# A three-stage transformer layer on eight cores: gathered tokens turned by DMA, repeated weight gathers left out, and another order of SP's queue

## The chip, the cores and the metric

The kernel runs on eight cores of one Trainium2 chip, all with the same program. A core takes one half of one of four sequences (4096 of 8192 tokens); keys and values of the other half it computes a second time, so no core waits for another. The metric is the device time of the slowest core in microseconds (us). The kernel before took 2478.2 us, the median of three runs (2470.72, 2478.2 and 2480.0).

## The reference

```python
x = L0_attn_x                                  # [4, 8192, 1024]
xn = _layernorm(x)
s = _L0_attn_ref(xn, ...)                      # linear attention, then an MLP of 4096
g = _silu(_L0_ffn_ref(xn, ...))                # mixture of experts
x = x + s * g

# attention part, 16 heads of 64
h = layer_norm(x, norm1_g, norm1_b)
q, k, v = split(einsum('bnc,oc->bno', h, qkv_w))
q = elu(q) + 1;  k = elu(k) + 1
kv = einsum('bhnd,bhne->bhde', k, v);  ksum = sum(k, axis=tokens)
z = 1 / (einsum('bhnd,bhd->bhn', q, ksum) + 1e-6)
x = x + proj(einsum('bhnd,bhde->bhne', q, kv) * z[..., None]) + proj_b
x = x + fc2(gelu(fc1(layer_norm(x, norm2_g, norm2_b))))

# experts: 16 routed (top 2, hidden 256), 2 shared (hidden 512)
weights, indices = top_k(softmax(flat @ router_w), 2)
weights = weights / (sum(weights) + 1e-9)
out = sum_shared((silu(x @ wg_s) * (x @ wu_s)) @ wd_s)
out = out + sum_e comb[:, e] * ((silu(x @ wg_r[e]) * (x @ wu_r[e])) @ wd_r[e])
```

## The kernel before

A core goes through four stages. Every engine has its own program, written out by hand, and they meet in semaphores; no scheduler reorders anything.

**Keys and values** (0 to about 597 us). 64 tiles of 128 tokens are normalized, turned on TensorE and multiplied with the key and value weights. The routing is computed beside it: each token's two experts, and for each of 79 slots of 128 tokens (`NJ`) the number of the expert (`widx`) and the list of its tokens (`tidS`). An expert's tokens fill consecutive slots; slots that no expert needs are given to expert 15. `kvblk`, line 991, is the last work of VectorE in this stage, and TensorE and GpSimd both wait for it (`a_kvb`).

**Routed and shared experts** (about 603 to 1290 us). `walk_m`, line 83, interleaves 96 units of the shared experts (64 of gate and up, 32 of down, 16 matmuls of 512 columns each) with 79 routed steps: three units first, then 6 units to 5 steps. A routed step `m_step(s)` on TensorE turns the gathered tokens of step s+1 (8 transposes through PSUM bank 0, line 436), turns the hidden of step s-1 (line 558), multiplies step s with its gate and up weights (line 565) and step s-1 with its down weights (line 534, `r_down`). VectorE copies the turned tokens from PSUM to `xsT` (line 1002). GpSimd issues for each step two gathers, of the 128 tokens into `xsR` (256 KB, line 1360) and of the expert's weights into `wt` (1.5 MB, line 1352). Three buffers each of `wt` and `xsR` go round; `load_w(s)` waits for the down matmuls of step s-3 (`r_d`), and the token gather of step s+1 stands behind it in GpSimd's order and in its DMA queue. SP's queue stores the result of a step (`ys_dr`, line 348) and that of a shared down unit (`sh_dr`, line 343). Near the end GpSimd loads the query weights `wq_b`, and the stage ends with them.

**Query stage** (about 1305 to 1567 us). Queries, the attention output, its projection and the residual, 32 tiles of 128 tokens (index i). SP's queue does in each turn i: load `xnB` of tile i+2 (line 363), store `y1B` of tile i (line 385), store `h2B` of tile i (line 387), each behind a wait. GpSimd turns `xnB` into `xpB`, VectorE adds the projection to it (line 1091) and ScalarE normalizes the sum (line 1299). After tile 7, SP issues one transpose by DMA of the first four tiles of `h2_dr` (line 374). It also loads the weights of the next stage into space that falls free (`xnT` from `fc1T`, `fc2q`).

**MLP** (about 1567 us to the end). fc1, gelu and fc2 in 8 groups of 512 tokens; the experts' results are gathered back and the output is written.

## Time and profile before

| what | value |
|---|---|
| runs, median of three | 2478.2 us |
| profiled execution | 2458.41 us |
| its span, slowest core (core 6) | 2456.9 us |
| other cores | 2432.7 to 2456.4 us |
| TensorE busy | 2269.2 us, 92% |
| VectorE, ScalarE, GpSimd busy | 44%, 34%, 19% |
| mean DMA rate | 160 GB/s |

The profile tells of one execution, on its slowest core. A busy share over the whole span says that TensorE is the busiest engine, and not what a change in one stage is worth; for that the rows below look at stretches of the span.

### The profile page before, as it was taken

How to read it: one execution, taken by the hardware profiler on the slowest of the kernel's cores; microseconds unless marked ns; L12 is line 12 of the kernel's file. 1: busy time of each engine (PE TensorE's matmuls, PEld its weight loads, DVE VectorE, ACT ScalarE, POOL GpSimd, SP SyncE). 2: the span in 40 equal slices, each digit the busy share in tenths (PEclk: the TensorE clock that was granted, in tenths of full speed). 3: DMA queues.
4: the chain of work that ended last, by engine and by line, in shares of the span. 5: the costliest groups of instructions: out<-in, count | busy, mean ns of one | idle time of the engine just before them, and what ended most of it. 6: DMA issues, size and time to landing. Idle time of an engine off the chain costs nothing.

```text
span 2456.9 us, 35681 instructions; the slowest of 8 cores (2432.7 to 2456.9 us)
## 1 busy us (share of the span) xinstructions
PE 2269.2 (92%) x11808; PEld 1081.3 (44%) x12039; DVE 1074.7 (44%) x1750; ACT 832.4 (34%) x1311; POOL 462.8 (19%) x426
## 2 busy tenths in 40 slices
PE   3999978998798999998887999799999999999998
PEld 1555534554344444444433444344444444444443
DVE  3566657886233222322226777232415051432414
ACT  1555534554122222322215777323131312223130
POOL 0000000001233323332334666101001010101000
PEclk9999989999899999999998999899999999999999
DMA  8799935833887877877895666932314141322312
GB/s 167 129 178 155 178 79 104 152 100 81 241 279 254 290 253 253 268 262 250 260 245 125 189 182 182 236 95 90 112 61 150 39 154 53 119 82 90 114 58 103
DMA packets 133458, 394.00 MB, mean 160 GB/s; under 512 B 45280, under 2 KB 45408, under 8 KB 121376
## 3 DMA queue, kind: packets, MB, share of 16 engines
q0 software_dynamic: 37472, 218.42, 36.6%
q1 hardware_dynamic: 95808, 173.28, 21.5%
q8 instruction: 103, 1.69, 0.3%
q14 instruction: 75, 0.61, 0.1%
HBM read 360.49 MB, written 104.60 MB: 189 GB/s over the span
## 4 chain that ended last, share of the span: by engine, by line
PE 80%; DMA 10%; issue 4%; DVE 3%; POOL 1%; ACT 1%; DVEq 0%; POOLq 0%; ACTq 0%; SPq 0%
PE ps L725 18%; PE ps L708 18%; PE ps L443 17%; PE ps L431 11%; DMA xsR<-xn_dr,tidS 7%; PE ps L565 4%; PE ps L680 4%; PE ps L436 2%; PE ps L534 2%; PE ps L609 2%; DMA wk_b<-wkT 1%; PE ps L469 1%; DMA xnB<-xn_dr 1%; DMA wq_b<-wqT 1%; POOL xnT L1369 1%
## 5 line engine op out<-in xcount | busy, mean ns | idle before, releaser
L708 PE MATMUL ps<-h2T,xnT 128*128 128x512 bf16 x2006 | 443.6, 381 | 9.6 <-ACT gel L1318 7.4
L725 PE MATMUL ps<-fc2q,gel 128*128 128x512 bf16 x2008 | 441.2, 379 | 2.1
L708 PEld LDWEIGHTS ps<-h2T,xnT 128*128 128x128 bf16 x2048 | 200.9, 98 | 251.2 <-issue 11.2
L725 PEld LDWEIGHTS ps<-fc2q,gel 128*128 128x128 bf16 x2048 | 200.4, 98 | 241.6
L1318 ACT ACTIVATE gel<-ps,cf_s 128x512 bf16<-128x512 f32 x256 | 175.6, 687 | 310.0 <-PE ps L708 310.0
L1447 POOL DMA_INDIRECT ygD<-ys_dr,posi x64 | 70.7, 1104 | 787.9 <-DVE tD L1135 737.4
L1141 DVE SCALAR_TENSOR_TENSOR tD<-sD,tD 128x1024 f32<-128x1024 f32 x32 | 39.2, 1226 | 369.0 <-ACT sD L1323 366.0
L1352 POOL DMA_INDIRECT wt<-wt_dr,widx x79 | 74.3, 941 | 426.2 <-PE ps L534 410.7
L1323 ACT ACTIVATE sD<-tD 128x1024 f32<-128x1024 f32 x32 | 33.7, 1054 | 356.4 <-DVE tD L1135 356.4
L565 PE MATMUL ps<-wt,xsT 128*128 128x512 bf16 x605 | 151.8, 395 | 2.0 <-issue 0.6
L1234 ACT ACTIVATE sgR<-ps 128x256 bf16<-128x256 f32 x79 | 30.3, 384 | 355.4 <-PE ps L565 355.4
L771 DVE SCALAR_TENSOR_TENSOR uA<-ps,r_t,bkb 128x1024 f32<-128x1024 f32 x64 | 82.1, 1284 | 140.1 <-PE ps L443 139.9
L1046 DVE TENSOR_TENSOR midC<-siC,ps 128x512 bf16<-128x512 bf16 x64 | 44.0, 688 | 222.9 <-PE ps L431 130.5
L680 PE MATMUL ps<-kvp,fqn 128*128 128x512 bf16 x502 | 123.6, 390 | 9.5 <-DVE y1B L1091 9.0
L431 PE MATMUL ps<-xnT,wsg 128*128 128x512 bf16 x502 | 124.8, 392 | 6.8 <-DVE kvblk L991 6.1
L431 PE MATMUL ps<-xnT,wq_b 128*128 128x512 bf16 x501 | 121.2, 383 | 9.5 <-issue 9.1
L443 PE MATMUL ps<-wv_b,xnT 128*128 128x512 bf16 x496 | 117.2, 385 | 6.7 <-DVE wv_b L960 4.6
L443 PE MATMUL ps<-wk_b,xnT 128*128 128x512 bf16 x498 | 116.1, 383 | 6.9 <-DVE wk_b L952 4.6
L609 PE MATMUL ps<-wsd,midC 128*128 128x512 bf16 x499 | 114.2, 379 | 8.8 <-DVE midC L1046 8.1
L443 PE MATMUL ps<-wk_b,xoT 128*128 128x512 bf16 x503 | 117.5, 385 | 4.9 <-DVE cuA L847 3.2
L431 PE MATMUL ps<-xnT,wsu 128*128 128x512 bf16 x503 | 120.1, 379 | 0.4
L1144 DVE TENSOR_TENSOR sD<-yD,ps 128x1024 f32<-128x1024 f32 x32 | 39.1, 1221 | 179.5 <-PE ps L725 179.5
(178 smaller groups left out, 2964.1 us busy)
## 6 DMA issues: line engine op xcount, KB each, us to landing
xA<-x SPq DMA_DIRECT2D x64, 512.0 KB, 6.8
wt_dr<-wr POOLq DMA_DIRECT2D x16, 1536.0 KB, 20.0
ys_dr<-ysR SPq DMA_DIRECT2D x79, 256.0 KB
y_dr<-y1B SPq DMA_DIRECT2D x32, 512.0 KB, 4.4
yD<-y_dr SPq DMA_DIRECT2D x32, 512.0 KB, 3.5
xD<-x SPq DMA_DIRECT2D x32, 512.0 KB
out<-xD SPq DMA_DIRECT2D x32, 512.0 KB, 2.6
xn_dr<-xtok SPq DMA_DIRECT2D x32, 256.0 KB, 7.2
```

What stands on the lines that cost most here:

```text
L431: last = t.matmul(out, lhs(c), rhs(c), start=c == 0, stop=c == NCH - 1)
L436: last = t.transpose(pbf(bank)[:, c * 128:(c + 1) * 128], src.ap()[:, c * 128:(c + 1) * 128], ident)
L443: last = t.matmul(pf(bank + h), lhs(c), rhs3[:, c, h * 512:(h + 1) * 512], start=c == 0, stop=c == NCH - 1)
L565: last = t.matmul(pf(2), xsT[s % 2].ap()[:, c * 128:(c + 1) * 128], wt[s % 3].ap()[:, c * 512:(c + 1) * 512], start=c == 0, stop=c == NCH - 1)
L609: last = t.matmul(pf(6 + h), midC.ap()[:, f * 512 + k * 128: f * 512 + (k + 1) * 128], wsd3[:, f, h * 512:(h + 1) * 512], start=f == 0, st ...
L680: last = t.matmul(pf(5 + n % 3), _t3(fqn[g % 2].ap(), 512)[:, c, k * 128:(k + 1) * 128], kvp3[:, c, h * 512:(h + 1) * 512], start=c == 0, ...
L708: last = t.matmul(pf(o % 4), fc13[:, c, o * 128:(o + 1) * 128], _t3(h2T.ap(), 512)[:, c, :], start=c == 0, stop=c == NCH - 1)
L725: last = t.matmul(pf(bank + h), gel.ap()[:, o * 512 + k * 128: o * 512 + (k + 1) * 128], fc2q[o // 8].ap()[:, (o % 8) * 1024 + h * 512: (o ...
L771: v.scalar_tensor_tensor(uA.ap(), pf(0, 1024), r1_t.ap()[:, i:i + 1], bkb1.ap(), op0=ALU.mult, op1=ALU.add).then_inc(a_u1, 1)
L1318: s.activation(gel.ap()[:, o * 512:(o + 1) * 512], pf(o % 4), AF.Gelu, bias=cc("f1b", o)).then_inc(d_gl, 1)
L1352: g.indirect_dma_start(out=wt[s % 3].ap(), out_offset=None, in_=wt_dr, in_offset=bass.IndirectOffsetOnAxis(ap=widx.ap()[:, s:s + 1], axis= ...
L1447: g.indirect_dma_start(out=ygD[k].ap(), out_offset=None, in_=ys_dr, in_offset=bass.IndirectOffsetOnAxis(ap=posi.ap()[:, i:i + 1], axis=0)) ...
```

## The change

It has five parts. In the routed stage, the gathered tokens are no longer turned by TensorE and copied by VectorE: SP issues a DMA transpose from `xsR` to `xsT` (`turn_xs`), two steps ahead; `xsR` has two buffers now and `xsT` three, and the token gather of step s waits for the turn of step s-2. The index of the weight gather gets 16*128 added where a slot's expert is that of the slot three before, whose weights lie in the same buffer; the gather has a bound of 2047, so that rows above it are not transferred. The first gathers wait for the places they overwrite and no longer for `kvblk`, and TensorE waits for `kvblk` only ahead of the first write to bank 7. In the query stage, SP stores `h2B` of tile i-1 where it stored that of tile i, and the first transpose of `h2_dr` becomes four of one tile each.

```diff
...
@@ -198,8 +198,8 @@
     wt = [Z.alloc(f"wt{i}", [128, 6144], BF16) for i in range(3)]
-    xsR = [Z.alloc(f"xsR{i}", [128, D], BF16) for i in range(3)]
-    xsT = [Z.alloc(f"xsT{i}", [128, D], BF16) for i in range(2)]
+    xsR = [Z.alloc(f"xsR{i}", [128, D], BF16) for i in range(2)]
+    xsT = [Z.alloc(f"xsT{i}", [128, D], BF16) for i in range(3)]
     hR = [Z.alloc(f"hR{i}", [128, 256], BF16) for i in range(2)]
...
@@ -342,12 +342,24 @@
+        def turn_xs(s):
+            e.wait_ge(r_xs[s % 2], 16 * (s // 2 + 1))
+            if s >= 3:
+                e.wait_ge(r_gu, s - 2)
+            e.dma_start(out=_t3(xsT[s % 3].ap(), 128), in_=xsR[s % 2].ap(),
+                        transpose=True).then_inc(r_tr[s % 3], 16)
         def m_step(s):
+            if s + 2 < NJ:
+                turn_xs(s + 2)
             if s >= 2:
+        turn_xs(0)
+        turn_xs(1)
         walk_m(m_unit, m_step, no_fold)
@@ -364,15 +376,23 @@
-            if g:
-                e.wait_ge(d_f1, 32 * g)
-            else:
-                for k in range(2):
-                    e.wait_ge(r_yst[k], 16 * ((NJ + 1 - k) // 2))
+            e.wait_ge(d_f1, 32 * g)
             for k in range(4):
                         transpose=True).then_inc(d_h2, 16)
+        def load_h2_first(k):
+            if k == 0:
+                for j in range(2):
+                    e.wait_ge(r_yst[j], 16 * ((NJ + 1 - j) // 2))
+            e.wait_ge(b_hst[k], 16)
+            e.dma_start(out=_t3(h2T.ap(), 512)[:, :, k * 128:(k + 1) * 128],
+                        in_=tok_rows(h2_dr, k), transpose=True).then_inc(d_h2q, 16)
+        def store_h2(i):
+            e.wait_ge(b_h2, i + 1)
+            e.dma_start(out=tok_rows(h2_dr, i), in_=h2B[i % 4].ap()).then_inc(b_hst[i % 4], 16)
@@ -383,10 +403,11 @@
             e.dma_start(out=tok_rows(y1_dr, i), in_=y1B[i % 3].ap()).then_inc(b_yst[i % 3], 16)
-            e.wait_ge(b_h2, i + 1)
-            e.dma_start(out=tok_rows(h2_dr, i), in_=h2B[i % 4].ap()).then_inc(b_hst[i % 4], 16)
-            if i == 7:
-                load_h2(0)
+            if i:
+                store_h2(i - 1)
+            if 8 <= i < 12:
+                load_h2_first(i - 8)
+        store_h2(NO - 1)
@@ -537,17 +558,7 @@
-        def r_tr(s):
-            t.wait_ge(r_xs[s % 3], 16 * (s // 3 + 1))
-            if s:
-                t.wait_ge(r_te, s)
-            transpose8(0, xsR[s % 3]).then_inc(r_trd, 1)
         def m_step(s):
-            if s == 0:
-                r_tr(0)
-            if s + 1 < NJ:
-                r_tr(s + 1)
             if s:
@@ -559,10 +570,10 @@
             if s < NJ:
-                t.wait_ge(r_te, s + 1)
+                t.wait_ge(r_tr[s % 3], 16 * (s // 3 + 1))
                 t.wait_ge(r_w[s % 3], 16 * (s // 3 + 1))
                 for c in range(NCH):
-                    last = t.matmul(pf(2), xsT[s % 2].ap()[:, c * 128:(c + 1) * 128],
+                    last = t.matmul(pf(2), xsT[s % 3].ap()[:, c * 128:(c + 1) * 128],
                                     wt[s % 3].ap()[:, c * 512:(c + 1) * 512],
@@ -579,6 +590,8 @@
             if f == 0:
+                if g == 0:
+                    t.wait_ge(a_kvb, 1)
                 t.wait_ge(c_dg, g + 1)
@@ -646,7 +659,6 @@
         t.wait_ge(a_vev, NA)
-        t.wait_ge(a_kvb, 1)
         walk_m(m_unit, m_step, m_fold)
...
@@ -863,13 +874,19 @@
         def route_widx():
             e3 = e80.ap().rearrange("p (j e) -> p j e", e=16)
             own.then(v.tensor_reduce(sm[:, 320:400], e3, axis=AX.X, op=ALU.add))
-            own.then(v.tensor_scalar(sm[:, 320:400], sm[:, 320:400], 15.0, 128.0,
-                                     op0=ALU.min, op1=ALU.mult))
-            own.mark(v.tensor_scalar(widx.ap(), sm[:, 320:400], cc("iop"), None, op0=ALU.add))
+            own.then(v.tensor_scalar(sm[:, 320:400], sm[:, 320:400], 15.0, None, op0=ALU.min))
+            own.then(v.tensor_tensor(e80.ap()[:, 0:77], sm[:, 323:400], sm[:, 320:397],
+                                     op=ALU.is_equal))
+            own.then(v.scalar_tensor_tensor(sm[:, 323:400], e80.ap()[:, 0:77], 16.0,
+                                            sm[:, 323:400], op0=ALU.mult, op1=ALU.add))
+            own.mark(v.tensor_scalar(widx.ap(), sm[:, 320:400], 128.0, cc("iop"),
+                                     op0=ALU.mult, op1=ALU.add))
@@ -995,12 +1012,6 @@
-        def r_evict(s):
-            v.wait_ge(r_trd, s + 1)
-            if s >= 2:
-                v.wait_ge(r_gu, s - 1)
-            v.tensor_copy(xsT[s % 2].ap(), pbf(0)).then_inc(r_te, 1)
         def r_hid(s):
...
@@ -1106,7 +1113,10 @@
         def scale_h2(g):
-            v.wait_ge(d_h2, 16 * (g + 1))
+            if g:
+                v.wait_ge(d_h2, 16 * g)
+            else:
+                v.wait_ge(d_h2q, 64)
             h3 = _t3(h2T.ap(), 512)
@@ -1346,21 +1356,23 @@
+        last_row = g.to_reg(2047)
         def load_w(s):
                 out=wt[s % 3].ap(), out_offset=None, in_=wt_dr,
-                in_offset=bass.IndirectOffsetOnAxis(ap=widx.ap()[:, s:s + 1], axis=0)
-                ).then_inc(r_w[s % 3], 16)
+                in_offset=bass.IndirectOffsetOnAxis(ap=widx.ap()[:, s:s + 1], axis=0),
+                bounds_check=last_row, oob_is_err=False).then_inc(r_w[s % 3], 16)
         def load_xs(s):
-            if s >= 3:
-                g.wait_ge(r_trd, s - 2)
+            if s >= 2:
+                g.wait_ge(r_tr[(s - 2) % 3], 16 * ((s - 2) // 3 + 1))
             g.indirect_dma_start(
-                out=xsR[s % 3].ap(), out_offset=None, in_=xn_dr,
+                out=xsR[s % 2].ap(), out_offset=None, in_=xn_dr,
                 in_offset=bass.IndirectOffsetOnAxis(ap=tidS.ap()[:, s:s + 1], axis=0)
-                ).then_inc(r_xs[s % 3], 16)
+                ).then_inc(r_xs[s % 2], 16)
@@ -1369,11 +1381,17 @@
-        g.wait_ge(a_kvb, 1)
+        g.wait_ge(a_k, NA)
+        load_w(0)
         g.wait_ge(t_tid, 1)
-        for s in range(3):
-            load_xs(s)
-            load_w(s)
+        g.wait_ge(a_nm, NA)
+        load_xs(0)
+        g.wait_ge(a_v, NA)
+        load_w(1)
+        load_xs(1)
+        g.wait_ge(a_u1, NA)
+        load_w(2)
+        load_xs(2)
         n = 0
```

TensorE, one step of the routed stage with the shared unit ahead of it, before (`wsg`, `wsu`: shared gate and up; `hR`: hidden; `wt` with `xsT`: routed gate and up; `wt` with `hTR`: routed down):

```order
L431 MATMUL ps<-xnT,wsg 128x512 x8
L431 MATMUL ps<-xnT,wsu 128x512 x8
L436 MATMUL ps<-cb_s,xsR_110 128x128 x8
L558 MATMUL ps<-cb_s,hR_116 128x128 x2
L565 MATMUL ps<-wt_109,xsT_113 128x512 x8
L534 MATMUL ps<-wt_108,hTR_118 128x512 x4
```

and now:

```order
L452 MATMUL ps<-xnT,wsg 128x512 x8
L452 MATMUL ps<-xnT,wsu 128x512 x8
L569 MATMUL ps<-cb_s,hR_116 128x128 x2
L576 MATMUL ps<-wt_109,xsT_114 128x512 x8
L555 MATMUL ps<-wt_108,hTR_118 128x512 x4
```

The eight transposes of `xsR` are gone from each step; all else stands as it stood.

SP's queue at the start of the routed stage, before:

```order
L348 DMA ys_dr<-ysR_119 128x1024
L348 DMA ys_dr<-ysR_120 128x1024
L348 DMA ys_dr<-ysR_119 128x1024
L343 DMA sh_dr<-shC_124 128x1024
L348 DMA ys_dr<-ysR_120 128x1024
```

and now:

```order
L350 DMA_TRANSPOSE xsT_112<-xsR_111 128x8x128
L350 DMA_TRANSPOSE xsT_113<-xsR_110 128x8x128
L358 DMA ys_dr<-ysR_119 128x1024
L350 DMA_TRANSPOSE xsT_114<-xsR_111 128x8x128
L358 DMA ys_dr<-ysR_120 128x1024
L350 DMA_TRANSPOSE xsT_112<-xsR_110 128x8x128
L358 DMA ys_dr<-ysR_119 128x1024
L343 DMA sh_dr<-shC_124 128x1024
```

Three turns (steps 0 to 2) stand ahead of these rows, which begin with those of steps 3 and 4. The store of the result of step s now stands behind the turn of step s+4, and the stores of the shared units stand between turns too.

SP's queue in the query stage, from tile 16 on before and at the same place now:

```order
L385 DMA y_dr<-y1B_159 128x1024
L387 DMA h_dr<-h2B_152 128x1024
L363 DMA xnB_151<-xn_dr 128x1024
L385 DMA y_dr<-y1B_160 128x1024
L387 DMA h_dr<-h2B_153 128x1024
L363 DMA xnB_150<-xn_dr 128x1024
```


```order
L405 DMA y_dr<-y1B_159 128x1024
L395 DMA h_dr<-h2B_155 128x1024
L375 DMA xnB_151<-xn_dr 128x1024
L405 DMA y_dr<-y1B_160 128x1024
L395 DMA h_dr<-h2B_152 128x1024
L375 DMA xnB_150<-xn_dr 128x1024
```

The store of `h2B` that stands behind a load of `xnB` and a store of `y1B` is now that of one tile earlier.

## Rows read from the trace of the kernel before

**Rows 1.** Windows: stretch, busy of PE, PEld, DVE, ACT, POOL, clock, DMA share, GB/s.

```profile
603.00:1290.00 687.00, 613.13 (x3297) 293.96 (x3360) 199.59 (x398) 164.80 (x246) 225.34 (x224) 0.96 0.80 259
1510.00:1560.00 50.00, 40.83 (x165) 17.21 (x167) 31.20 (x57) 23.83 (x45) 21.92 (x15) 0.90 0.84 218
1560.00:1575.00 15.00, 7.65 (x25) 2.73 (x23) 3.03 (x6) 6.42 (x10) 4.02 (x4) 0.66 0.88 190
```

**Rows 2.** Waits of PE, 603 to 1290 us: total us, times, longest.

```profile
PE ps L436 <- DMA xsR<-xn_dr,tidS: 39.5, 24, 10.6
PE ps L534 <- DVE hTR L1015: 13.0, 6, 2.5
```

**Rows 3.** Timeline, 709 to 725 us, PE and POOL: start, took, instruction, idle before.

```profile
709.75 0.61 PE L436 MATMUL ps<-cb_s,xsR 128*128 128x128 bf16 x8
...
710.20 0.28 PE L558 MATMUL ps<-cb_s,hR 128*128 128x128 bf16 x2
...
712.04 1.03 PE L534 MATMUL ps<-wt,hTR 128*128 128x512 bf16 x4
...
712.90 1.89 PE L431 MATMUL ps<-xnT,wsg 128*128 128x512 bf16 x8
...
713.83 0.94 POOL L1352 DMA_INDIRECT wt<-wt_dr,widx  x1 [7.86 <-PE ps L534]
...
715.07 0.95 POOL L1360 DMA_INDIRECT xsR<-xn_dr,tidS  x1 [0.30 <-issue]
...
716.36 0.61 PE L436 MATMUL ps<-cb_s,xsR 128*128 128x128 bf16 x8
...
724.45 0.61 PE L436 MATMUL ps<-cb_s,xsR 128*128 128x128 bf16 x8 [1.33 <-DMA xsR<-xn_dr,tidS]
```

**Rows 4.** Line 1002 on DVE: count, duration min/median/max in ns.

```profile
L1002 DVE COPY xsT<-ps x79: 680/683/693, 616.2 to 1275.9; 128x1024 bf16<-128x1024 bf16 x79
```

**Rows 5.** Chain of waits, longest pieces: start, us, what.

```profile
642.33 22.72 DMA xsR<-xn_dr,tidS
...
1272.82 21.07 DMA wq_b<-wqT
```

**Rows 6.** DMA queues, 603 to 1290 us: packets, MB, share of 16 engines.

```profile
q0 software_dynamic: 19535, 148.71, 68.1%
```

**Rows 7.** Tile h2T on SP: issue time in ns, and from issue to landing in us.

```profile
L374 SPq DMA_TRANSPOSE h2T<-h_dr x8: 3754/3977/6651, 1393.9 to 2284.4; - x8
...
DMA to landing us min/median/max: 6.0/6.0/8.7
```

**Rows 8.** Windows again, within the transpose issued at 2284.4 us.

```profile
2286.00:2288.00 2.00, 2.00 (x11) 0.90 (x10) 1.11 (x1) 0.00 (x0) 0.00 (x0) 1.00 1.24 267
```

**Rows 9.** Timeline around the start of the routed stage.

```profile
596.97 0.24 DVE L909 SCALAR_TENSOR_TENSOR tidS<-ps,tidF 128x80 int32<-128x80 f32 x1
...
602.57 1.87 PE L431 MATMUL ps<-xnT,wsg 128*128 128x512 bf16 x4 [6.06 <-DVE kvblk L991]
...
603.11 1.04 POOL L1360 DMA_INDIRECT xsR<-xn_dr,tidS  x1 [37.65 <-DVE kvblk L991]
```

**Rows 10.** Timeline around the end of the query stage, SP, POOL and PE.

```profile
1529.72 0.34 SPq L387 DMA_DIRECT2D h_dr<-h2B  x1
1530.15 0.39 SPq L363 DMA_DIRECT2D xnB<-xn_dr  x1
...
1533.64 8.75 PE L680 MATMUL ps<-kvp,fqn 128*128 128x512 bf16 x31 [3.94 <-DVE y1B L1091]
...
1538.96 0.34 SPq L387 DMA_DIRECT2D h_dr<-h2B  x1
1539.39 0.41 SPq L363 DMA_DIRECT2D xnB<-xn_dr  x1
...
1542.26 2.12 POOL L1411 TENSOR_TENSOR xpB<-xnB,pjb_s 128x1024 f32<-128x1024 bf16 x1 [9.78 <-DMA xnB<-xn_dr]
...
1569.97 10.25 PE L708 MATMUL ps<-h2T,xnT 128*128 128x512 bf16 x34 [7.35 <-ACT gel L1318]
```

More of the change, by code:

```diff
@@ L277, in build_core @@
     r_w = [sem(f"r_w{i}") for i in range(3)]
[L278 to L279 removed]
+    r_xs = [sem(f"r_xs{i}") for i in range(2)]
+    r_tr = [sem(f"r_tr{i}") for i in range(3)]; r_gu = sem("r_gu"); r_si = sem("r_si")
     r_h = sem("r_h"); r_ht = sem("r_ht"); r_he = sem("r_he"); r_d = sem("r_d")
```

9 lines of the change are left out of this document (1 added, 8 removed).

## The prediction

> **What bounds the kernel now.** I read the windows first. From 603 to 1290 us TensorE is busy for 613 of 687 us, at a granted clock of 0.96, and the 16 DMA engines are busy for 0.80 of the time; in the two stretches after 1510 us the clock falls to 0.90 and 0.66 and TensorE sits idle for 9.2 and 7.4 us [rows 1]. TensorE is thus what the routed stage lasts for, with 74 us of gaps in it and DMA engines not far from full. Then the waits in that stage: 39.5 us in 24 waits end when a gather of tokens lands, the longest 10.6 us, and 13.0 us in 6 waits when VectorE has copied the turned hidden [rows 2]. The timeline shows how a gather comes too late: the down matmuls of a step are over at 712.90, GpSimd issues the next weights at 713.83 and the tokens behind them at 715.07, and TensorE stands still for 1.33 us until the tokens have landed, at about 724.4 [rows 3]. So three things can be won there: TensorE's own transposes, the waits, and what the clock loses after them. In the other two places that the change touches, the chain of waits and the timelines show a DMA in the chain [rows 5, 9, 10].
>
> **The routed stage, TensorE's own work.** From the first of eight transposes to the next instruction 0.45 us pass (709.75 to 710.20) [rows 3]. All 79 groups go: 79 x 0.45 = **35.6 us**, all on the engine that bounds the stage. VectorE loses 79 copies of 0.683 us [rows 4]; it isn't full, but a copy stands ahead of that of the hidden, on which TensorE waits six times. I count 6 x 0.68 = **4 us** of the 13.0 us [rows 2, 4]; the bounds are 0 and 13.
>
> **The gathers left out.** Routing the reference's own inputs gives each core 70 to 73 slots in use, four or five to an expert, and on every core 48 slots whose weights have to be fetched and 31 whose weights lie in the buffer already. The weight gathers are 79 x 1.573 = 124.3 MB of the 148.7 MB of their queue, whose packets fill 68.1% of 16 engines over 687 us, or 468 us [rows 6]. By bytes that is 391 us, 4.95 us for each, so 31 fewer free 153 us of DMA time. Inside a transpose of 1 MB, 267 GB/s move at a share of 1.24 [rows 8], so one of 256 KB (0.262 MB) fills the engines for 0.262/0.267 x 1.24 = 1.22 us, and 79 turns for 96 us. The engines' work goes from 0.80 x 687 = 550 us [rows 1] to 550 - 153 + 96 = 493 us. They don't become the bound by this sum.
>
> **Which waits are left.** A missing gather helps only its own slot: three of an expert's four or five slots still fetch, and each gather may only start when the down matmuls of three steps before are done. In the tightest place (one shared unit between steps, so in three windows of five) TensorE needs, from the end of those to its use of the weights, two units of 3.46 us (712.90 to 716.36), a step of 1.84 + 0.86 us (710.20 to 712.04 to 712.90) and the two turns of the hidden in the next, 0.1 us: 9.7 us in all [rows 3]. The weights are issued after 0.93 us; weights and tokens together landed 10.6 us after that (713.83 to 724.4) [rows 3]. The tokens are a seventh of the bytes and were issued 1.24 us later, so the weights alone are there 8 to 9.5 us after their issue, 8.9 to 10.4 us in the window of 9.7. I take 0.7 us of wait in 27 tight windows (0.6 of the 45 fetching slots after the first three): 18 us. The bounds are 0 and 27 x 1.5 = 40 us.
>
> The turn adds a wait chain of its own. The tokens of step s+2 land some 11 us after the end of step s-1's routed part, the turn starts, and TensorE needs it at 3 units and 2 steps = 15.9 us or more. That leaves 4.9 us. A transpose of four times the bytes took 3.75 to 6.65 us to issue and 6.0 to 8.7 us to land [rows 7]; a quarter of the issue and the same 2 us behind it make 3 us alone (bounds 2 and 8.7). Alone it fits, but beside the next weights it may not. Behind a turn that waits for its tokens, SP's queue holds the stores of results and of shared units; ScalarE can't overwrite `ysR` before its store has landed, and its next silu and TensorE's next down matmuls wait behind that. For these two I take 10 us; the bounds are 0 and, at 1.5 us in 76 steps, 114 us. The longest wait, 10.6 us, is behind the load of `kvp` from 641 us on, where the chain has 22.72 us from issue to landing [rows 2, 5]; that load stands where it stood, and I keep 8 us. So 39.5 us of waits become 18 + 10 + 8 = 36 us, **3.5 us** won. The clock of 0.96 costs about 0.04 x 613 = 25 us [rows 1]; shorter gaps give back **3 us** of it, between 0 and 15.
>
> What speaks against the change in the Trainium skill is a table, VectorE: DVE Perf Modes, section "The three transpose paths": a 128x128 block of bf16 takes 390 ns on TensorE and 1309 ns through the DMA's crossbar, and it advises TensorE where PSUM will do. By that figure a turn of eight blocks would take an estimated 10.5 us, more than a step. The trace of the transpose that it has, 32 such blocks in 6.0 us, disagrees, and its eight on TensorE take 0.45 us [rows 3, 7].
>
> **The ends of the stage.** `tidS` is there at 597.2 us, but the first gather starts at 603.11 and TensorE at 602.57, after 6.06 us of wait for `kvblk` [rows 9]. Now TensorE does its first eight gate matmuls in that time, and then waits for VectorE again, for `kvblk` and the four pairs behind it that the next instruction reads: **1.5 us** won (bounds 0 and 3.5, the eight at half clock). The gathers come 6 us earlier, where three units (10 us) cover them anyway. At the other end `wq_b` takes 21.07 us to land [rows 5] with 1.5 MB of weights ahead of it; those are gone (slots 72 to 78 repeat expert 15): by the 4.95 us above, **4 us** (bounds 0 and 6.7, which is all that TensorE waits for it).
>
> **The end of the query stage.** The load of `xnB` at 1530.15 stands right behind a store of `h2B` at 1529.72, and so does that at 1539.39 behind one at 1538.96; the tile of the first is added at 1542.26 after 9.78 us of wait, while `fc1T` and `fc2q` load. TensorE waits 3.94 us there, and 7.35 us at 1569.97 for ScalarE, which has to normalize the last tile first [rows 10]. Idle time and lost clock from 1510 to 1575 sum to 9.2 + 7.4 + 0.10 x 41 + 0.34 x 7.7 = 23 us [rows 1]. Now each `h2B` store is one tile older and waits for nothing, so a load goes some 4 us earlier, the first even ahead of the big loads. Two tiles gain 4 us each and one gets out of their traffic, which was worth some 6 us of 9.78: **14 us** (bounds 3 and 20). The four small transposes issue for 1 us each where one issued for 6.65 us, in a stretch without waits of TensorE: nothing.
>
> **The sum.** 35.6 + 4 + 3.5 + 3 + 1.5 + 4 + 14 = 65.6 us, and I take 66. The profiled execution of 2458.4 us becomes 2392 us. The median of the runs is 19.8 us above it; kept as it is, that makes 2478.2 - 66 = **2412 us**.
>
> **The rivals.** A, the waits vanish: weights and turns land in their windows, as the lower bounds allow. Then the 36 us fall to the 8 behind `kvp` and the clock gives back 15 us: 28 + 12 = 40 us more, 2372 us. For it speaks that the DMA engines have less to do; against it that a window has only 0.3 us above the middle of its range.
>
> B, SP's queue becomes the chain: every turn waits for tokens, a store waits for the turn, and ScalarE and TensorE for the store. This needs only the order of the queue and the 4.9 us above. At 1 us in each of 76 steps in place of my 10 us it gives 2412 + 66 = 2478 us, no change; it decides from 0.87 us a step on. Against it: a step with weights left out frees its queue, and nearly half of the period's stores have a step of slack. The skill's DMA: Bandwidth & Descriptors, section "Queues, rings and completion order", says that each DMA engine takes turns between queues packet by packet; by that a turn would sit between the large pieces of a weight gather until that is over, and I see no row that shows how it does.
>
> C, the slower one: a turn from SBUF to SBUF costs far more than a quarter of the one from memory. No row shows one; the dearest near it is the whole 1 MB, 4 x 1.22 = 4.9 us of all engines for each turn. Then the engines have 550 - 153 + 79 x 4.9 = 784 us of work, the stage lasts at least that long, 97 us more than now, and with the 20 us of the other places the kernel takes 2478 + 97 - 20 = 2555 us. It decides from (687 + 20 - 397) / 79 = 3.9 us a turn. Against it speaks that the same pieces move either way.
>
> D, a weight gather above the bound still moves its bytes: 550 + 96 = 646 us of DMA work in a stage of some 640 us, so that waits grow by about 35 us, and 2447 us. For it speaks only that the trace has no such gather.
>
> **How the numbers follow.** The forecast has 0.52, A 0.23, B 0.11, C 0.06, D 0.08. The likeliest one's own range, from its bounds, is 2385 to 2445 us. The range of 2366 to 2470 us takes in A and D and leaves out C and the worse half of B. A measurement of this kernel can tell about 0.5%, 12 us. Faster by more: forecast, A, D and a small part of B, 0.86. Within it: most of B, 0.06. Slower: C and the rest of B, 0.08.
>
> **What would show it.** In the changed kernel: no transposes of `xsR` on TensorE; 31 of 79 weight gathers without packets, the queue's bytes from 148.7 to about 100 MB; in the routed stage TensorE waiting for `wt` for some 18 us, for `xsT` and `ysR` together for 10; the stage's clock at or above 0.96; transposes that land in about 3 us; near 1530 us `xnB` loads ahead of `h2B` stores, and fc1 some 14 us earlier behind the last projection. The prediction is wrong if TensorE waits more than 1 us a step for turns or stores, if a turn keeps the engines for more than 3.9 us, or if the tail of the query stage is held by the traffic of `fc2q` and not by the order.

## The result: slower, 2518 us

| | before | after |
|---|---|---|
| runs, median of four | 2479.1 us | 2517.9 us |
| the same without the longer executions | 2478.2 us | 2516.7 us |
| profiled execution, slowest core | 2456.9 us | 2515.2 us |
| all cores | 2432.7 to 2456.9 us | 2449.3 to 2515.2 us |
| ratio after / before, 95% interval | | 1.0166 [1.0134, 1.0198] |

Forecast were 2412 us, in a range of 2366 to 2470 us; the kernel became slower by about 41 us. (Now and then an execution of any of these kernels is some per cent longer, with the cores of one half of the chip at a lower clock; the ratios, and the medians from here on, are made without those.)

To see where the time went I divide the span of every core in four: up to the first matmul of the shared gate weights, from there to the last copy into `ysR` (the routed stage), from there to the first query matmul, and from there to the first fc2 matmul. What follows takes 836.0 us in every kernel but one (e11 below, 836.7). All are worked out from the traces, as means over eight cores, in us:

| kernel | start | routed stage | gap | query stage | end |
|---|---|---|---|---|---|
| before | 601.1 | 680.8 | 13.1 | 315.4 | 2446.3 |
| after | 596.1 | 733.0 | 6.4 | 312.3 | 2483.8 |

Three of the four places are shorter: the start by 5.0 us, the gap (the wait for `wq_b`) by 6.7, the query stage by 3.1. The routed stage is 52.2 us longer. Two things have to be kept in mind with this table. The shorter start is mostly a wait that has moved: TensorE does its first eight matmuls early and then stands still for 6.6 us, now inside the routed stage (the last line of the waits below). Counted from the end of `kvblk`, its second shared unit starts 7.0 us later in after and 6.1 us later before. And every row is one execution: that of before ends 9 us sooner on the mean of its cores than its others (2446.3 us against 2450.1 to 2458.3), and a kernel whose routed stage is that of before (e7 below) shows 686.6 us there. Differences of 6 to 9 us are not clear by themselves.

In the routed stage the busy sums of the profile look like this; the columns are those of [rows 1], for the stretch of its first row, on the slowest core of after:

```profile
603.00:1290.00 687.00, 537.46 (x2415) 236.01 (x2465) 137.83 (x302) 143.47 (x223) 204.73 (x199) 0.91 0.78 204
```

TensorE was busy for 613 of these 687 us, and is for 537 now; the granted clock has gone from 0.96 to 0.91, and the DMA engines move 204 GB/s in place of 259 while being busy for almost the same share. On the mean of the eight cores the clock of this stage, from the second shared unit on, goes from 0.977 to 0.925. The bytes themselves went down as the diff says. The queues from 603 to 1350 us (packets, MB, share of 16 engines), beside [rows 6]:

```profile
q0 software_dynamic: 19530, 98.66, 45.5%
q1 hardware_dynamic: 97974, 47.89, 31.5%
```

The waits of after from 603 to 1350 us (engine, line, releaser: total us, times, longest):

```profile
POOL wt L1364 <- PE ps L555: 355.0, 70, 14.5
ACT ysR L1250 <- DMA ys_dr<-ysR: 253.0, 39, 22.4
...
DVE midC L1053 <- ACT siC L1264: 199.7, 22, 23.0
...
POOL xsR L1372 <- DMA xsT<-xsR: 113.0, 22, 16.0
...
PE ps L622 <- DVE midC L1053: 44.1, 8, 19.4
...
PE ps L576 <- DMA xsT<-xsR: 38.1, 11, 11.5
PE ps L555 <- DVE hTR L1026: 33.8, 14, 5.4
PE ps L576 <- DMA wt<-wt_dr,widx: 14.9, 2, 14.6
...
PE ps L599 <- DVE dgC L1041: 6.6, 1, 6.6
```

No wait of TensorE names `xsR` any more [rows 2], and none of it is for a store. But read from the top: ScalarE waits 253 us until a store of `ysR` has landed, VectorE 200 us for the silu of ScalarE, TensorE 44 and 34 us for VectorE, and 38 us for the turn itself. GpSimd can't issue the next gather of tokens for 113 us because a turn hasn't landed. And SP's own queue:

```profile
SPq L347 <- DMA xsR<-xn_dr,tidS: 398.4, 63, 22.5
```

63 of 79 turns made SP wait for their tokens, 398 us in all, with a store behind each. The chain of waits has the result (start, us, what; four pieces of many):

```profile
635.22 8.76 DMA xsR<-xn_dr,tidS
645.55 22.46 DMA ys_dr<-ysR
...
1094.95 23.12 DMA ys_dr<-ysR
...
1336.64 15.63 DMA xsT<-xsR
```

A store of 256 KB takes 23 us there. What happens in such a place is best seen in the timeline of after around it (start, us, instruction, idle time before and what ended it):

```profile
1093.41 1.00 POOL L1364 DMA_INDIRECT wt<-wt_dr,widx  x1 [7.58 <-PE ps L555]
1093.58 1.25 SPq L350 DMA_TRANSPOSE xsT<-xsR  x1
...
1094.95 0.50 SPq L358 DMA_DIRECT2D ys_dr<-ysR  x1
...
1099.57 1.00 POOL L1364 DMA_INDIRECT wt<-wt_dr,widx  x1 [3.75 <-PE ps L555]
...
1116.54 0.95 POOL L1372 DMA_INDIRECT xsR<-xn_dr,tidS  x1 [15.96 <-DMA xsT<-xsR]
1117.00 1.01 PE L576 MATMUL ps<-wt,xsT 128*128 128x512 bf16 x2 [14.64 <-DMA wt<-wt_dr,widx]
1118.03 1.24 SPq L350 DMA_TRANSPOSE xsT<-xsR  x1
1118.15 1.02 ACT L1250 ACTIVATE ysR<-ps 128x1024 bf16<-128x1024 f32 x1 [19.69 <-DMA ys_dr<-ysR]
```

A gather of weights (1093.41) and a turn (1093.58) are issued within 0.2 us. The turn lands at about 1116.5, the gather at about 1117.0, and the store that was issued behind the turn (1094.95) at about 1118.1: some 23 us for each of them. TensorE stands still for 14.64 us. The windows of the same place:

```profile
1093.00:1097.00 4.00, 4.00 (x22) 1.87 (x21) 0.74 (x2) 1.51 (x2) 1.95 (x2) 1.00 1.33 142
1097.00:1100.00 3.00, 3.00 (x16) 1.35 (x14) 0.57 (x2) 0.38 (x1) 0.43 (x1) 1.00 1.09 33
1100.00:1104.00 4.00, 2.35 (x13) 1.00 (x11) 0.00 (x0) 0.00 (x0) 0.58 (x1) 1.00 1.47 113
1104.00:1108.00 4.00, 0.00 (x0) 0.00 (x0) 0.00 (x0) 0.00 (x0) 0.00 (x0) 0.90 0.61 122
1108.00:1112.00 4.00, 0.00 (x0) 0.00 (x0) 0.00 (x0) 0.00 (x0) 0.00 (x0) 0.50 0.40 120
1112.00:1116.00 4.00, 0.00 (x0) 0.00 (x0) 0.00 (x0) 0.00 (x0) 0.00 (x0) 0.50 0.32 129
```

Over these 23 us the engines move 113 GB/s; inside the transpose of `h2T`, undisturbed, they moved 267 [rows 8]. The view books a piece (a single DMA packet) with the window in which it starts, so the shares have to be read with the records of the pieces. Laid over the time in which they ran, the pieces hold 0.88, 1.17, 1.04, 1.03, 0.75 and 0.36 of 16 engines in the six windows. The engines are thus not idle from 1104 on; some of them are held by single pieces. Six pieces of 12 KB of weights, which take 0.46 us in the median, start between 1101.4 and 1101.7 and last 6.3 to 11.3 us; the last of them is over at 1113.0. The clock is at 1.00 up to where TensorE stops (about 1102.4), at 0.90 in the window from 1104 and at 0.50, the lower of its two levels, 1.2 GHz, in the next.

### The profile page after: what moved, and what is told of

Its sections match the earlier page's. It is cut to its first block, busy times and chain, and to the rows that moved or that the text cites. A ratio compares the mean times of both kernels' runs of the same rounds, so it can differ in the third digit from the quotient of the medians.

```text
span 2515.2 us, 34281 instructions; the slowest of 8 cores (2449.3 to 2515.2 us)
## 1 busy us (share of the span) xinstructions
PE 2255.5 (90%) x11187; PEld 1049.4 (42%) x11407; DVE 1016.1 (40%) x1673; ACT 827.3 (33%) x1311; POOL 467.6 (19%) x426
## 4 chain that ended last, share of the span: by engine, by line
PE 74%; DMA 14%; issue 5%; DVE 4%; SPq 1%; ACT 1%; POOL 1%; DVEq 0%; ACTq 0%; POOLq 0%
PE ps L736 17%; PE ps L719 17%; PE ps L464 17%; PE ps L452 9%; DMA ys_dr<-ysR 6%; DMA xsR<-xn_dr,tidS 5%; PE ps L692 4%; PE ps L576 3%; PE ps L622 3%; PE ps L555 2%; DMA wk_b<-wkT 1%; PE ps L457 1%; PE ps L490 1%; SPq L350 1%; DMA xsT<-xsR 1%
## 5 line engine op out<-in xcount | busy, mean ns | idle before, releaser
L576 PE MATMUL ps<-wt,xsT 128*128 128x512 bf16 x617 | 157.3, 397 | 64.3 <-DMA xsT<-xsR 47.8
L1053 DVE TENSOR_TENSOR midC<-siC,ps 128x512 bf16<-128x512 bf16 x64 | 44.0, 688 | 357.7 <-ACT siC L1264 199.7
L1250 ACT ACTIVATE ysR<-ps 128x1024 bf16<-128x1024 f32 x79 | 80.9, 1024 | 310.2 <-DMA ys_dr<-ysR 267.7
L622 PE MATMUL ps<-wsd,midC 128*128 128x512 bf16 x503 | 123.5, 399 | 44.6 <-DVE midC L1053 44.1
L1364 POOL DMA_INDIRECT wt<-wt_dr,widx x79 | 79.4, 1006 | 410.2 <-PE ps L555 355.0
L1333 ACT ACTIVATE sD<-tD 128x1024 f32<-128x1024 f32 x32 | 33.7, 1055 | 356.4 <-DVE tD L1145 356.4
L555 PE MATMUL ps<-wt,hTR 128*128 128x512 bf16 x310 | 85.6, 398 | 37.6 <-DVE hTR L1026 33.8
## 6 DMA issues: line engine op xcount, KB each, us to landing
wt_dr<-wr POOLq DMA_DIRECT2D x16, 1536.0 KB, 19.4
```

The source lines that it names most:

```text
L555: last = t.matmul(pf(4 + h), hTR[s % 2].ap()[:, m * 128:(m + 1) * 128], wt[s % 3].ap()[:, 4096 + m * 1024 + h * 512: 4096 + m * 1024 + (h ...
L576: last = t.matmul(pf(2), xsT[s % 3].ap()[:, c * 128:(c + 1) * 128], wt[s % 3].ap()[:, c * 512:(c + 1) * 512], start=c == 0, stop=c == NCH - 1)
L622: last = t.matmul(pf(6 + h), midC.ap()[:, f * 512 + k * 128: f * 512 + (k + 1) * 128], wsd3[:, f, h * 512:(h + 1) * 512], start=f == 0, st ...
L1250: s.activation(ysR[n % 2].ap(), pf(4, 1024), AF.Copy).then_inc(r_ye, 1)
L1364: g.indirect_dma_start(out=wt[s % 3].ap(), out_offset=None, in_=wt_dr, in_offset=bass.IndirectOffsetOnAxis(ap=widx.ap()[:, s:s + 1], axis= ...
```

## The experiments

Two theories stood after this. **Store**: a turn waits for its tokens in SP's queue, and the stores behind it block ScalarE (the prediction's rival B). **Collision**: a turn and a gather of weights slow each other down in the DMA engines, so that the turn itself is late. The stages of all runs, as means over eight cores:

| kernel | runs, median | ratio | start | routed | gap | query |
|---|---|---|---|---|---|---|
| e1, turn on TensorE | 2432.4 | 0.9853 | 597.1 | 667.7 | 6.5 | 313.2 |
| e2, store first | 2472.8 | 1.0003 | 596.2 | 704.4 | 6.0 | 312.8 |
| e3, ScalarE stores | 2539.0 | 1.0229 | 595.0 | 746.5 | 6.0 | 312.3 |
| e4, no weights | 2381.5, one run | | 597.1 | 619.7 | 6.4 | 313.5 |
| e5, all gathers | 2593.6 | 1.0487 | 596.7 | 821.1 | 6.0 | 313.7 |
| e6, never at once | 2687.3 | 1.0871 | 597.1 | 911.8 | 19.4 | 312.8 |
| e7, query order only | 2471.0, two runs | | 603.5 | 686.6 | 11.0 | 312.8 |
| e8, e1 and late transposes | 2411.9 | 0.9764 | 596.5 | 647.7 | 7.6 | 312.9 |
| e9, e1, no weights | 2434.3, one run | | 602.9 | 648.6 | 6.6 | 313.5 |
| e10, late transposes only | 2446.8 | 0.9906 | 602.5 | 669.0 | 15.1 | 315.6 |
| e11, skip only | 2440.3, two runs | | 607.5 | 662.0 | 6.2 | 315.0 |
| e12, all that helps | 2387.5 | 0.9672 | 595.1 | 638.4 | 6.9 | 300.0 |

In e9 and e11 two cores reach the routed stage at 623 to 626 us; that lengthens the start there, and nothing behind it. The profiled execution of e2 took 2504.3 us, more than its median; its waits below are read from cores 0 to 3, which ended 35 us sooner than the others.

### e1: everything but the turn

The tokens are turned on TensorE and copied by VectorE as before; the rest of the change stays.

```diff
+        def r_tr(s):
+            t.wait_ge(r_xs[s % 3], 16 * (s // 3 + 1))
+            if s:
+                t.wait_ge(r_te, s)
+            transpose8(0, xsR[s % 3]).then_inc(r_trd, 1)
```

> The kernel before with three of the change's parts (weight gathers left out, first gathers by their places, SP's order in the query stage), and the tokens still turned by TensorE. Theory Q (the turn by DMA and its place in SP's queue cost the time): this kernel is faster than before by the other parts alone, about 2450 us (14 us in the query stage, 5 at the ends of the routed stage, 5 to 15 of its waits for gathers). Rival R (one of the other three parts is what makes the changed kernel slow): as slow as the changed kernel, 2500 us or more.

It took 2432.4 us, a ratio of 0.9853 [0.9828, 0.9878] to before. The other parts of the change are therefore good for some 36 us, and the turn by DMA costs more than twice that: 2516.7 - 2432.4 = 84 us, and 733.0 - 667.7 = 65.3 us of routed stage in the mean of the cores (the slowest core is the one with the most trouble). TensorE still waits for tokens [rows 2], on the slowest core as long as this, and on the mean of the cores 24.4 us in place of 39.9:

```profile
PE ps L445 <- DMA xsR<-xn_dr,tidS: 33.7, 20, 11.7
```

### e2: the store of a result ahead of the turn

```diff
         def m_step(s):
-            if s + 2 < NJ:
-                turn_xs(s + 2)
             if s >= 2:
                 e.wait_ge(r_ye, s - 1)
                 e.dma_start(out=tok_rows(ys_dr, s - 2), in_=ysR[s % 2].ap())...
+            if s + 2 < NJ:
+                turn_xs(s + 2)
```

> The changed kernel, but in each step SP issues the store of a result ahead of the turn and not behind it. Theory Q1 (stores that stand behind turns in SP's queue hold ScalarE, which waited 268 us for them, and through it VectorE and TensorE): ScalarE's waits for stores fall under 50 us and the time to about 2430 us. Rival Q2 (the turn itself lands too late beside a weight gather and TensorE waits for it whatever stands around it): about as slow as the changed kernel, 2500 us, with 50 us or more of waits for xsT.

2472.8 us, 1.0003 [0.9969, 1.0037]: no change against before, 44 us less than after and 40 us more than e1. Waits of TensorE and of ScalarE, 603 to 1350 us, on core 1:

```profile
PE ps L576 <- DMA xsT<-xsR: 98.0, 16, 18.6
...
ACT ysR L1250 <- DMA ys_dr<-ysR: 5.1, 3, 2.1
```

ScalarE's long waits for stores are gone, and with them VectorE's. What is left on TensorE is the wait for the turn itself: 81 us on the mean of the eight cores, and 41 in after (core 1 is the highest of the four, the others have 51 to 67). What had been waiting behind the store now waits for the turn. On cores 0 to 3 the routed stage lasts 689.4 us, of after 736.5, of e1 670.0; on all eight it is 704.4, 733.0 and 667.7. So Store is right about the way in which the delay spreads, and about half of the 84 us; it leaves 40 us over e1 that it can't explain. Neither of the two expected times (2430, or 2500 and more) came out.

### e3: ScalarE's own queue stores

```diff
...
             s.activation(ysR[n % 2].ap(), ...).then_inc(r_ye, 1)
+            s.wait_ge(r_ye, n + 1)
+            s.dma_start(out=tok_rows(ys_dr, n), in_=ysR[n % 2].ap()).then_inc(r_yst[n % 2], 16)
```

SP's stores of `ysR` are taken out; those of the shared units stay between its turns.

> The changed kernel with the stores of results issued by ScalarE, right behind the copy, in a queue without turns. Theory Q1: no wait of ScalarE for a store is left, TensorE waits only for weights and turns, about 2420 us, or 2430 if ScalarE's own wait ahead of the issue costs some. Rival Q2: no gain beyond 10 us on the changed kernel.

2539.0 us, 1.0229 [1.0133, 1.0325]: slower than e2, and not, as expected, like it. ScalarE doesn't wait for stores here either, and TensorE waits for turns longer still, 119 us on the mean of the cores. On the slowest one:

```profile
PE ps L569 <- DMA xsT<-xsR: 137.9, 16, 18.8
```

More transfers run beside a turn when the stores have a queue of their own, but whether that is the reason was not tried. It is left open.

### e4: no gathers of weights

Here the last operand makes every comparison true, so that from the fourth slot on no weights are transferred; the routed matmuls use those of the first three slots. All instructions stay.

```diff
-            own.then(v.tensor_tensor(e80.ap()[:, 0:77], sm[:, 323:400], sm[:, 320:397],
+            own.then(v.tensor_tensor(e80.ap()[:, 0:77], sm[:, 323:400], sm[:, 323:400],
```

> The changed kernel with all weight gathers from the fourth slot on left out (the index of every slot is put above the bound, so most slots compute with another expert's weights). Theory Q3 (a turn is slow only because it shares the DMA engines with a weight gather): every turn outside the loads of kvp and wq_b lands as the fast ones did, some 2.3 us after its issue, ScalarE's waits for stores all but vanish and the routed stage lasts about 600 us, 2400 us or less in all. Rival (the turns hold the queue by themselves): the waits for stores stay above 150 us and the time above 2480 us.

2381.5 us in one run; the routed stage lasts 619.7 us, 113 us less than after, though the order in SP's queue is that of after. Its waits on the turn, and what the turns take to land (us, min, median, max):

```profile
PE ps L576 <- DMA xsT<-xsR: 13.9, 3, 10.0
...
L350 SPq DMA_TRANSPOSE xsT<-xsR x79: 1232/1239/2080, 602.8 to 1199.9; - x79
...
DMA to landing us min/median/max: 3.0/3.1/16.6
```

A turn takes 3.1 us, and fits. (The one of 16.6 us, and most of the waits for turns, belong to the last turn, which starts within 2 us of the load of `wq_b`.) SP's order by itself does little harm (ScalarE waits 46 us for stores, in place of 253). That is Collision's case, and the stage is 20 us longer than the 600 us expected.

### e5: all 79 gathers made

The instruction that adds 16 to the expert's number of a repeated slot (16*128 to its index) is left out, the rest is as after.

```diff
-            own.then(v.scalar_tensor_tensor(sm[:, 323:400], e80.ap()[:, 0:77], 16.0,
-                                            sm[:, 323:400], op0=ALU.mult, op1=ALU.add))
```

> The changed kernel with all 79 weight gathers made (the index is not raised; the bound stays). Theory C (a turn is slow where it meets a weight gather in the DMA engines): 79 gathers meet nearly every turn where 48 met some 35 of 79, so the routed stage grows by 31/48 of what the turns cost it now, 65 us against the first experiment: some 40 us more than the changed kernel, about 2560 us, and few turns land within 3 us. Rival (turns are late for a reason of their own, such as the wait for their tokens, and the weights only fill idle engines): within 10 us of the changed kernel.

2593.6 us, 1.0487 [1.0438, 1.0535]: 77 us more than after, where 40 were expected. With 3, 48 and 79 gathers (e4, after, e5) the routed stage lasts 620, 733 and 821 us: 2.5 us for each gather from e4 to after, 2.8 us from after to e5. With the turn on TensorE the 45 gathers between cost 667.7 - 648.6 = 19 us in all (e1 and e9), 0.4 us each, and 31 more 18.8 us (before and e11). The turns of e5:

```profile
DMA to landing us min/median/max: 3.0/7.8/26.7
```

The same instruction on the same bytes, and the median goes from 3.1 us beside no gather to 7.8 us where, by the packets (below), 54 to 65 of 79 turns have one beside them.

### e6: gathers and turns one after the other

```diff
         def load_w(s):
             if s >= 3:
                 g.wait_ge(r_d, s - 2)
+                g.wait_ge(r_tr[s % 3], 16 * (s // 3 + 1))
```

The gather of slot s now waits until the turn of step s has landed, so no turn is under way when it starts.

> The changed kernel, but the weight gather of a step is issued only when the turn of that step has landed, so that the two never share the DMA engines. Theory C: turns outside the loads of kvp and wq_b land 2.6 us after their issue as they do alone, TensorE's waits for xsT and ScalarE's for stores go, and the waits move to the weights, which now stand in a row behind tokens and turn: a cycle of 10 to 14 us for each of 45 fetching steps, 2480 to 2560 us in all. Rival (some turns are slow by themselves): turns of 10 us and more remain, 6 or more to a core, and so do the waits for xsT.

2687.3 us, 1.0871 [1.0833, 1.0910], the slowest of all and far above the 2480 to 2560 us expected, and yet its turns are quick:

```profile
DMA to landing us min/median/max: 3.0/3.1/11.7
...
POOL wt L1365 <- DMA xsT<-xsR: 505.7, 58, 21.8
PE ps L576 <- DMA wt<-wt_dr,widx: 175.9, 40, 17.1
...
ACT ysR L1250 <- DMA ys_dr<-ysR: 98.2, 28, 13.6
```

It shows both halves of the dilemma. Kept apart, the turns are as quick as in e4, with 48 gathers in the kernel: it is not the number of bytes in a step that makes a turn slow, but being under way at the same time. And the time that this takes isn't there: GpSimd waits 506 us for turns, and TensorE 176 us for weights. ScalarE's waits for stores didn't go either, as had been expected, since the stores still stand behind turns that wait for their tokens.

### e4, e6 and after by their packets

In the records of the single DMA packets I took, for each turn of six cores of after (those on which all 48 gathers are recorded), the time from its issue to the end of its last piece of 256 bytes, and whether a piece of a gather of weights was moving while those of the turn were. It is 2.6 us in the median on each of the six cores where none was (40 to 46 turns a core), and 6.9 to 8.5 us, 7.2 to 8.4 us in the mean and at most 19.0 to 20.3 us where one was (33 to 39 turns). In e4 and in e6 77 of 79 were clear. Among the clear turns one is slow on each core: the last, which starts some 2 us or less behind the load of `wq_b` (2 MB) and takes 10.4 to 15.1 us in after and 8.7 to 17.4 us on the same cores of e4, where no weights move. So it is not something special to the gather; a large plain load beside a turn does it too.

Weights come in pieces of 12 KB that take 0.46 us in the median. On cores 0 to 3, 8, 1, 17 and 0 of them take over 4 us in after, the longest 11.3 us, and each of these has pieces of a turn moving in its time; before, and in e1, e4 and e6 to e12, none on any core takes so long. So an engine now and then stands over one piece, only where the two meet, and a transfer is over when the last of its pieces is. These long pieces are not the whole of it: core 3 has none, and its routed stage is still 55 us longer than that of the same core in e1. Nor do they order the cores: core 2, with the most, is the slowest (2515.2 us), but core 7, with 11, is the fastest (2449.3 us). What in the engine makes it stand isn't shown by any row here.

### e9: e1 without weights

e1 with the edit of e4, so that here too no weights are transferred from the fourth slot on: the price of TensorE's turn with no traffic in the way.

> The first experiment (tokens turned by TensorE) with all weight gathers from the fourth slot on left out, so that the two ways of turning stand against each other without traffic of weights (most slots compute with another expert's weights). The prediction counted 35.6 us for the transposes and 4 us for VectorE's copies, so against the fourth experiment (2380 us span, routed stage 620 us on the mean of the cores) this one should take 35 to 40 us more: a routed stage of 655 to 660 us. Rival (the turn by DMA costs the stage something even then, by waits behind turns): less than 20 us between the two.

The routed stage lasts 648.6 us, against 619.7 of e4. Freed from the gathers, the turn by DMA does win 28.9 us, between the 35 to 40 expected and the rival's 20. The prediction's 35.6 and 4 us stand on this; it is 10.7 us less. The clock is a part of that: on the mean of the cores it is 0.976 in e4 and 0.987 in e9, by an estimate some 6 us of TensorE's work in the stage. What makes the rest isn't shown.

### e7 and e11: the query order and the skip alone

Before, with SP's order in the query stage only:

```diff
-            e.wait_ge(b_h2, i + 1)
-            e.dma_start(out=tok_rows(h2_dr, i), in_=h2B[i % 4].ap())...
+            if i:
+                store_h2(i - 1)
+            if 8 <= i < 12:
+                load_h2_first(i - 8)
```

> The kernel before with the new order of SP's queue in the query stage alone. My prediction said 14 us faster; the stage's length in the first experiment says 2 us (313 against 315 us, mean of the cores). Theory T (the last loads of xnB wait for the traffic of fc1T and fc2q, wherever SP issues them): 0 to 5 us faster, with a load of xnB still waited for by GpSimd for 10 us or more. Rival: 10 us or more faster.

It took 2465.6 and 2476.4 us, where before took 2466.1 to 2475.2 beside it: no gain that two executions can show, and not the 10 us of the rival. The stage itself lasts 312.8 us in place of 315.4. Counted from the first query matmul, on the mean of the cores, the last load of `xnB` is issued at 235.4 us in place of 240.7, but lands at 252.0 in place of 253.9. From the tile `xnB` on SP, issue to landing, before, and then e7:

```profile
DMA to landing us min/median/max: 2.6/4.4/14.6
```

```profile
DMA to landing us min/median/max: 2.9/4.3/17.5
```

And before with the skip of repeated gathers only:

```diff
+                bounds_check=last_row, oob_is_err=False).then_inc(r_w[s % 3], 16)
```

> The kernel before with the 31 repeated weight gathers left out, alone. The stages of the first experiment say 13 us in the routed stage (of which the first gathers' places can be a part) and 7 us ahead of the query stage, where wq_b lands sooner: about 2458 us. Rival (left-out gathers matter only beside turns by DMA): within 8 us of the kernel before.

It took 2448.9 and 2431.7 us, where before took 2464.7 to 2474.0 beside it: some 26 us less, without an interval. The routed stage is 662.0 us in place of 680.8, and the gap 6.2 in place of 13.1. The skip is where e1 has its gain; that e1's routed stage is only 13.1 us shorter is the wait of 6.6 us that has moved into it. TensorE's waits for tokens are 23.5 us on the mean of the cores in place of 39.9.

### e8 and e10: the transposes behind the matmuls

If TensorE keeps the turn, it can wait less for its tokens. The transposes of step s+1 move behind the gate and up matmuls of step s, 2 us later, and VectorE's copy behind that of the hidden. e8 is e1 with it:

```diff
         def m_step(s):
-            if s + 1 < NJ:
-                r_tr(s + 1)
             if s:
...
+            if s + 1 < NJ:
+                r_tr(s + 1)
```

> The first experiment with TensorE's transposes of the next step's tokens moved behind the gate and up matmuls, 1.8 us later, and VectorE's copy behind that of the hidden and the product. The gathered tokens, for which TensorE waited 34 us in 20 waits of mostly 0.5 to 2 us, then mostly arrive in time, and the transposes cover VectorE's copy of the hidden (10 us of waits). If the waits are a matter of those few microseconds: 15 to 25 us faster than the first experiment, about 2412 us. Rival (TensorE then waits for the weights instead, which land just ahead of the tokens): within 5 us of the first experiment, 2433 us.

2411.9 us, 0.9764 [0.9729, 0.9798]. The 33.7 us of e1 have become 10.7, all of it in the one wait behind the load of `kvp`, and 9.6 us for weights. From 603 to 1290 us:

```profile
PE ps L445 <- DMA xsR<-xn_dr,tidS: 10.7, 1, 10.7
PE ps L572 <- DMA wt<-wt_dr,widx: 9.6, 11, 1.7
```

e10 is before with this alone:

> The kernel before with the transposes of the next tokens behind the gate and up matmuls, and nothing else changed; all 79 weight gathers are made. If the place of the transposes is what the eighth experiment won (20 us on the first), it wins here too: about 2455 us. Rival (it needs gathers that are left out, since with all of them TensorE waits for the weights themselves): within 8 us of the kernel before.

2446.8 us, 0.9906 [0.9876, 0.9937]; the routed stage goes from 680.8 to 669.0 us. Of the routed stage e1 takes 13 us and e10 12, and e8, with both, 33.

### e12: the best version

e8 with two loads placed otherwise: `kvp` in eight pieces of 256 KB, every third step, and the last load of `fc2q` behind the last addition into `xpB`.

```diff
-            if s == 5:
-                g.dma_start(out=_t3(kvp.ap(), D), in_=kc(projT)).then_inc(s_pj, 16)
+            if 5 <= s < 29 and s % 3 == 2:
+                c = (s - 5) // 3
+                g.dma_start(out=_t3(kvp.ap(), D)[:, c, :],
+                            in_=projT[c * 128:(c + 1) * 128, :]).then_inc(s_pj, 16)
...
-        load_f2(1)
...
+        load_f2(1)
```

> The eighth experiment with two loads moved: kvp comes in eight pieces, one behind every third step from the sixth on, where it came in one piece behind the sixth (TensorE waited 10.7 us for tokens behind it), and the second quarter of the fc2 weights is loaded behind the last three additions that need xnB and not ahead of them. If both waits are due to the large load ahead: 8 us less in the routed stage and 8 to 10 us less in the query stage, about 2396 us. Rival: the pieces of kvp each cost 1 to 2 us of wait and the last loads of xnB are held by fc1T, so no more than 5 us in all.

2387.5 us, 0.9672 [0.9653, 0.9691]: 3.3% faster than before, and 5% faster than after. Waits of TensorE from 603 to 1290 us, its two waits at the end of the query stage, and the landing of `xnB`:

```profile
PE ps L572 <- DMA wt<-wt_dr,widx: 9.4, 10, 2.9
...
PE ps L445 <- DMA xsR<-xn_dr,tidS: 3.4, 3, 2.0
...
PE ps L690 <- DVE y1B L1105: 4.2, 1, 4.2
...
PE ps L718 <- ACT gel L1335: 1.8, 1, 1.8
...
DMA to landing us min/median/max: 2.5/4.2/6.5
```

The longest landing of an `xnB` is 6.5 us in place of 17.5 in e7 and 16.9 in e8 (each on its slowest core), and the query stage 300.0 us in place of 312.9 in e8.

## Why the prediction was wrong

- **TensorE's work, 35.6 us, and the copy ahead of `hTR`, 4 us.** The instructions are gone as said. Measured with nothing in the way (e9 against e4) the turn is worth 28.9 us, not 39.6. TensorE waited 33.8 us for `hTR` in after in place of 13.0 [rows 2]: VectorE itself was waiting, for 199.7 us, for the silu of ScalarE.
- **"Alone it fits, but beside the next weights it may not."** This is the step that failed. 3 us alone was right (3.1 in e4). For turns and stores together I took 10 us, between 0 and 114. What after shows is 65.3 us more than e1 in the routed stage, where the turn should have won 28.9: turns and stores cost some 94 us, in waits and in what the clock loses after them (on the mean of the cores TensorE's gaps sum to 49 us in e1 and 125 in after, and its clock is 0.981 and 0.925). It was inside the bounds, and I took a value near their lower end without a row for the overlap. With 31 of 79 gathers left out the two still meet: 33 to 39 of 79 turns have a gather beside them.
- **"They don't become the bound by this sum."** I counted the work of the DMA engines, 493 us in the stage. On the mean of the cores it is 569 us in after, spread over a longer stage, and so the share of 0.78 looks as forecast. Without the turns the count was right, 397 us against 400 in e1; the turns take 169 us in after (and 121 without weights, e4 against e9) in place of 96. Even so the engines are not full, and a sum of work can't see that a turn lasts three times as long beside a gather.
- **Rival B** named the chain as it came about, turn to store to ScalarE to TensorE, and put it at 1 us a step, with a chance of 0.11. It came to 94/76 = 1.2 us a step. (Its limit should have been 1.0 us a step and not 0.87, as 10 us of it are in the forecast already.) But B's cause was SP's order alone, and e2 shows that its order is about half of the 84 us between after and e1; e4 shows that without gathers the same order is harmless. The sentence that I cited beside it, that each DMA engine takes turns between queues packet by packet (the Trainium skill, DMA: Bandwidth & Descriptors, section "Queues, rings and completion order"), pointed to the right place. The trace agrees that both move in the same time (from 1097 to 1100 us of after the turn's pieces hold 0.78 and the gather's 0.39 of 16 engines), and the measured price is 7 to 9 us for a turn in place of 2.6.
- **Rival C** put the whole price on the turn itself, 3.9 us of all engines. It is refuted by e4: 3.1 us from issue to landing. **Rival D**, that a gather above the bound still moves its bytes, is refuted by the bytes below.
- **The table of the Trainium skill** (VectorE: DVE Perf Modes, section "The three transpose paths") gave, by its figure for a block, an estimated 10.5 us a turn. Alone a turn takes 3.1 us, so the measurement decides against that figure as a price for each of eight blocks; the same page's advice (section "Rules for kernel authors" of the Trainium skill), TensorE where PSUM will do, is what e1 and e12 bear out, for another reason.
- **The gathers left out.** Right in its bytes: 98.7 MB against 148.7 [rows 6], about 100 forecast. TensorE's waits for gathers were to fall from 39.5 to 18 + 8 = 26 us; without the turn that came out, 24.4 us on the mean of the cores in e1, and the skip alone shortened the routed stage by 18.8 us (e11). What ate it up in the sum were the 10 us for turns and stores, which became 94. The clock, for which I took 3 us, went from 0.977 to 0.981 in e1, about as forecast, and to 0.925 in after.
- **The start, 1.5 us, and `wq_b`, 4 us.** TensorE starts 5.0 us earlier in after and 4.0 in e1, but then waits 6.6 us for VectorE, and its second unit comes 0.9 us later behind `kvblk` than before: nothing was won, near the lower bound. The gap is shorter by 6.7, at the upper bound.
- **The end of the query stage, 14 us.** Measured 3.1 us (e7: 2.6), the lower bound. This step failed too, as its own last condition said it might: "if the tail of the query stage is held by the traffic of `fc2q` and not by the order". The loads did go earlier, 5.2 us where I had said 4, but the last one took longer to land: the longest 14.6 us before and 17.5 us in e7. e12 moves a load of `fc2q` away, and wins 13 us.

The four terms of the routed stage promised -46 us. Measured from the second shared unit on, so without the wait that has moved, the stage goes from 675 to 655 us without the turn by DMA (e1) and to 720 with it.

## What to carry to other kernels

Price a DMA that is added by what is under way when it starts, not by its bytes or by its time alone: here 256 KB took 3 us beside nothing and 7 to 9 us, at times 20, beside a gather of 1.5 MB, and they met in most steps that had a gather. In a queue that works in order, nothing that frees a buffer should stand behind an instruction that waits for a DMA; and where one operand of a matmul comes late, moving its use by 2 us was worth 20 us here (e8 against e1), not much less than the 29 us that taking the work off the engine could win at best.

## What was new of the hardware

- A DMA transpose from SBUF to SBUF of 128x1024 bf16 costs SP 1.22 to 1.25 us in the median to issue (after, e4, e6) and lands in 3.0 to 3.1 us. Beside a gather of 1.5 MB from GpSimd's queue both have been seen to take 23 us, in which the DMA engines move 113 GB/s and single pieces of 12 KB hold one for up to 11.3 us in place of 0.46.
- An indirect gather whose rows are all above its bound moves no weights, and its instruction takes GpSimd about as long as one that transfers. Of after, the tile `wt` on GpSimd (count; ns min/median/max), with all 79 between 997 and 1078 ns, 31 of them without a transfer (before, without the bound, they took 932 to 989 ns):

```profile
L1364 POOL DMA_INDIRECT wt<-wt_dr,widx x79: 997/1001/1078, 594.5 to 1333.7; - x79
```
